# A cross-attention kernel whose x and ctx arrive laid out by columns, so that TensorE transposes neither

**Profiler page.** How to read it: one execution, slowest core, us unless ns; L and a number is a source line. 1 busy time by engine, 2 the same in 40 slices (tenths; PEclk the granted TensorE clock), 3 DMA queues, 4 the chain that set the end, 5 groups by cost and what they waited for, 6 DMA issues and landing times.

```text
span 2384.3 us, 55133 instructions
## 1 busy us (share of the span) xinstructions
PE 2240.4 (94%) x18056; PEld 2092.1 (88%) x18056; DVE 1243.1 (52%) x2853; ACT 1356.2 (57%) x4308; POOL 280.4 (12%) x1000
## 2 busy tenths in 40 slices
PE   7899999999999999999999999999999999699999
PEld 6889888888888888888889888888888888589999
DVE  7555555555555555555545555555555555433333
ACT  6566666666666666666656666666666666521111
POOL 0100000000000000000000000000000000033332
PEclk8999999999999999999999999999999999889999
DMA  8566656666666666656666666666665665456665
GB/s 269 95 102 104 107 99 102 107 103 101 103 108 103 101 103 107 102 102 104 92 100 100 101 101 109 104 100 104 107 104 101 102 108 76 85 195 228 231 220 187
DMA packets 180575, 284.80 MB, mean 119 GB/s; under 512 B 13984, under 2 KB 116512, under 8 KB 180288
## 3 DMA queue, kind: packets, MB, share of 16 engines
q1 hardware_dynamic: 171584, 260.23, 59.6%
q10 hardware_dynamic: 8704, 20.97, 2.2%
HBM read 112.72 MB, written 42.60 MB: 65 GB/s over the span
## 4 chain that ended last, share of the span: by engine, by line
PE 84%; DMA 7%; DVE 3%; issue 2%; ACT 2%; SPq 1%; DVEq 0%; ACTq 0%; POOL 0%
PE acc L733 50%; DMA stacked<-qk 7%; PE scoresT L859 6%; PE scores L733 6%; PE scoresT L733 6%; PE pv L813 6%; PE scores L844 5%; PE scoresT L829 3%; PE acc L746 2%; SPq L333 1%; DVE wk_lo L584 1%; ACT qk L462 1%; DVE cT_lo L626 0%; ACT cT_hi L462 0%; DMA x_in<-in_L_xattn_w_out_dram 0%
## 5 line engine op out<-in xcount | busy, mean ns | idle before, releaser
L484 ACT ACTIVATE scores<-scores,neg_max 128x248 f32<-128x248 f32 x1280 | 563.9, 441 | 78.9 <-DVE neg_max L648 74.5
L535 ACT ACTIVATE probsT<-scoresT 128x1024 f32<-128x1024 f32 x320 | 330.9, 1034 | 228.7 <-PE scoresT L859 228.6
L733 PE MATMUL acc<-cT_hi,wk_hi 128*128 128x248 f32 (+1 forms) x1320 | 385.9, 292 | 6.7 <-DVE wk_lo L584 5.0
L733 PE MATMUL acc<-cT_lo,wk_hi 128*128 128x248 f32 (+1 forms) x1320 | 380.3, 288 | 0.0
L733 PE MATMUL acc<-cT_hi,wk_lo 128*128 128x248 f32 (+1 forms) x1320 | 380.0, 288 | 0.0
L648 DVE TENSOR_REDUCE neg_max<-scores 128x4 f32<-128x992 f32 x320 | 377.7, 1180 | 0.0
L733 PE MATMUL acc<-wv_hi,cT_hi 128*128 128x320 f32 x1056 | 340.9, 323 | 0.7 <-DVE xT_lo L601 0.6
L733 PE MATMUL acc<-wv_hi,cT_lo 128*128 128x320 f32 x1056 | 326.6, 309 | 0.0
L733 PE MATMUL acc<-wv_lo,cT_hi 128*128 128x320 f32 x1056 | 326.4, 309 | 0.0
L389 POOL TENSOR_TENSOR shift<-neg_max,logs 128x8 f32<-128x8 f32 x320 | 65.1, 203 | 1806.0 <-ACT logs L499 1806.0
L733 PEld LDWEIGHTS acc<-cT_hi,wk_hi 128*128 128x128 f32 x1320 | 263.1, 199 | 14.1 <-DVE cT_lo L626 6.6
(11 more groups left out here) (93 smaller groups left out, 4379.1 us busy)
## 6 DMA issues: line engine op xcount, KB each, us to landing
stacked<-qk SPq DMA_DIRECT2D x480, 256.0 KB, 5.9
ctx_in<-in_ctx_dram SPq DMA_DIRECT2D x32, 1024.0 KB, 5.0
x_in<-in_x_dram SPq DMA_DIRECT2D x32, 640.0 KB, 6.8
attn_dram<-attnT SPq DMA_DIRECT2D x160, 128.0 KB, 5.9
spare<-in_x_dram SPq DMA_DIRECT2D x32, 640.0 KB, 5.3
out_dram<-spare ACTq DMA_DIRECT2D x32, 640.0 KB, 6.9
x_in<-attn_dram SPq DMA_DIRECT2D x16, 640.0 KB, 7.1
v<-attn_dram SPq DMA_DIRECT2D x16, 640.0 KB, 6.7
```

The lines of the kernel that those rows point to most:

```text
L484: ins = nc.scalar.activation(scores[:, h, 0:TEXT], scores[:, h, 0:TEXT], ACT.Exp, bias=neg_max[:, r, 0, h:h + 1], accum_out=sums[:, r, 0, ...
L535: nc.scalar.activation(probsT[:, t, :, :], scoresT[:, :, :], ACT.Exp).then_inc(probsT_done, 1)
L733: mm = nc.tensor.matmul(to, stationary(s_part, n), moving(m_part, n), start=(n == 0 and s_part == 0 and m_part == 0), stop=(n == blocks - ...
```

**Starting point.**

- profiled execution, span: 2384.3 us (median of the timed runs 2387.87 us)
- PE busy: 2240.4 us, 94%
- DVE busy: 1243.1 us, 52%
- ACT busy: 1356.2 us, 57%
- chain that ended last: PE 84%, DMA 7%, DVE 3%, issue 2%, ACT 2%
- transposes (L746) in that chain: 2%

**Reference program.**

```python
q = heads(x @ w_q); k = heads(text @ w_k); v = heads(text @ w_v)
out_text = merge(softmax(q @ k.T / sqrt(32)) @ v)
k_ip = heads(ip @ w_k_ip); v_ip = heads(ip @ w_v_ip)
out_ip = merge(softmax(q @ k_ip.T / sqrt(32) + mask_ip(boxes)) @ v_ip)
out = (out_text + out_ip) @ w_out + b_out + x
```

**Change tried.** The host lays x, ctx and the image tokens out by columns (`_columns`). They land with the contraction along the partitions; ScalarE makes hi and VectorE lo straight from the landing buffers, x in two parts and ctx in four. The transposes and their acc items are gone, and the acc bank of an item depends on the period's turn. In step 9, x of the next period is split after the q of chunk 4 and ahead of ScalarE's second probabilities and of VectorE's sums; ctx is split at the end of the step, after the k of chunk 4. The loads of the next x and ctx are issued in step 1. On VectorE the q of chunk 0 is finished in step 0 ahead of the copy into stacked; on TensorE k chunk 0 follows the first scoresT of step 1's chunk.

```diff
     WORK = [
-        [("ctxT", 0), ("q", 0), ("ctxT", 1), ("ctxT", 2), ("ctxT", 3)],
+        [("q", 0)],
         [("k", 0)],
...
-        [("q", 4), ("k", 4), ("xT", 0), ("xT", 1), ("xT", 2)],
+        [("q", 4), ("k", 4)],
     ]
-    AHEAD_OF_EXP = [1, 0, 0, 0, 0, 0, 0, 0, 0, 0]
-    AHEAD_OF_LOGS = [3, 1, 0, 1, 0, 1, 0, 1, 0, 1]
-    DVE_WORK = [WORK[0][:-2], WORK[0][-2:] + WORK[1], *WORK[2:-1], WORK[-1][:-1]]
-    AHEAD_OF_SUMS = [1, 2, 0, 1, 0, 1, 0, 1, 0, 1]
+    AHEAD_OF_LOGS = [1, 1, 0, 1, 0, 1, 0, 1, 0, 1]
+    AHEAD_OF_SUMS = [1, 1, 0, 1, 0, 1, 0, 1, 0, 1]
+    X_PARTS = ((0, 3), (3, 5))
+    C_PARTS = ((0, 2), (2, 4), (4, 6), (6, 8))
...
# SyncE, period
-                        if s == 0 and cur and not first(b) and not last(b):
-                            sp.wait_ge(acc_full, item_number(b - 1, ("xT", 2)) + 1)
-                            sp.dma_start(x_in[:, :, :], in_blocks(x[b + 1])).then_inc(x_loaded, 16)
                         if s == 1 and cur and not last(b):
-                            sp.wait_ge(acc_full, item_number(b, ("ctxT", 3)) + 1)
-                            sp.dma_start(ctx_in[:, :, :], in_blocks(ctx[b + 1])).then_inc(ctx_loaded, 16)
+                            sp.wait_ge(x_lo_done, len(X_PARTS) * (b + 1))
+                            sp.dma_start(x_in[:, :, :], x_cols[b + 1]).then_inc(x_loaded, 16)
+                            sp.wait_ge(c_lo_done, len(C_PARTS) * (b + 2))
+                            sp.dma_start(ctx_in[:, :, :], ctx_cols[b + 1]).then_inc(ctx_loaded, 16)
...
# ScalarE
+                def x_leading(b):
+                    act.wait_ge(x_loaded, 16 * (b + 1))
+                    if not first(b):
+                        act.wait_ge(acc_full, item_number(b - 1, ("q", CHUNKS - 1)) + 1)
+                    for at, end in X_PARTS:
+                        nc.scalar.activation(xT_hi[:, at:end, :], x_in[:, at:end, :], ACT.Copy).then_inc(x_hi_done, 1)
+                def ctx_leading(load, items):
+                    act.wait_ge(ctx_loaded, 16 * (load + 1))
+                    if started(items):
+                        act.wait_ge(acc_full, items)
+                    for at, end in C_PARTS:
+                        nc.scalar.activation(cT_hi[:, at:end, :], ctx_in[:, at:end, :], ACT.Copy).then_inc(c_hi_done, 1)
...
-                        for item in items[:AHEAD_OF_EXP[s]]:
-                            split_hi(b, turn, item)
...
-                        for item in items[AHEAD_OF_EXP[s]:AHEAD_OF_LOGS[s]]:
+                        for item in items[:AHEAD_OF_LOGS[s]]:
                             split_hi(b, turn, item)
+                        if s == STEPS - 1 and cur and not last(b):
+                            x_leading(b + 1)
                         if transposed:
                             probabilities(transposed, 1)
                         if got:
                             act.wait_ge(ip_step, 4 * n + 4)
                             nc.scalar.activation(logs[:, r, :, :], sums[:, r, :, :], ACT.Ln).then_inc(logs_done, 1)
                         for item in items[AHEAD_OF_LOGS[s]:]:
-                            if s == 0 and item == items[-1] and prev:
-                                probabilities(chunk_at(b, turn, 1, 7, prev, cur), 0)
                             split_hi(b, turn, item)
-                        if s == 0 and not cur:
+                        if s == STEPS - 1 and cur and not last(b):
+                            ctx_leading(b + 2, item_number(b, ("k", CHUNKS - 1)) + 1)
+                        if s == 0 and prev:
                             probabilities(chunk_at(b, turn, 1, 7, prev, cur), 0)
...
# VectorE (x_rest and ctx_rest subtract part by part, after x_hi_done and c_hi_done)
-                        if s == 0 and prev:
-                            split_lo(b - 1, turn, WORK[-1][-1])
-                        items = DVE_WORK[s] if cur else []
-                        if s < 2:
-                            for item in items[:AHEAD_OF_SUMS[s]]:
-                                split_lo(b, turn, item)
+                        items = WORK[s] if cur else []
...
+                        for item in items[:AHEAD_OF_SUMS[s]]:
+                            split_lo(b, turn, item)
+                        if s == STEPS - 1 and cur and not last(b):
+                            x_rest(b + 1)
                         got = chunk_at(b, turn, s, 6, prev, cur)
...
                         for item in items[AHEAD_OF_SUMS[s]:]:
                             split_lo(b, turn, item)
+                        if s == STEPS - 1 and cur and not last(b):
+                            ctx_rest(b + 2)
...
# TensorE
-                        for blk in range(2 * g, min(2 * g + 2, blocks)):
-                            for t in range(QB):
-                                at = ((blk - 2 * g) * QB + t) * P
-                                mm = nc.tensor.transpose(to[:, at:at + P], source[:, t, blk * P:(blk + 1) * P],
-                                                         ident_sb[:, :])
...
-                    if item == ("q", 0) and not first(b):
-                        late = (acc_free, {DB - 1: item_number(b - 1, ("xT", 2)) + 1})
+                    if item == ("q", 0):
+                        late = (x_lo_done, {at: len(X_PARTS) * b + n + 1 for n, (at, _) in enumerate(X_PARTS)})
                     if item == ("k", 0):
-                        late = (acc_free, {2 * g: item_number(b, ("ctxT", g)) + 1 for g in range(4)})
+                        late = (c_lo_done, {at: len(C_PARTS) * (b + 1) + n + 1 for n, (at, _) in enumerate(C_PARTS)})
```

More of the change, by code:

```diff
@@ L41, in started, with decoupled_cross_attention @@
     return not isinstance(count, int) or count > 0
-def decoupled_cross_attention(nc, x, ctx, boxes, w_q, w_k, w_v, w_k_ip, w_v_ip, w_out, b_out, grid, ident,
-                              key_rows, out):
+def decoupled_cross_attention(nc, x, boxes, w_q, w_k, w_v, w_k_ip, w_v_ip, w_out, b_out, x_cols, ctx_cols, ip_cols,
+                              grid, ident, key_rows, out):
     B, S, D = x.shape
-    C = ctx.shape[2]
-    DB, CB = D // P, C // P
+    DB, CB = x_cols.shape[2], ctx_cols.shape[2]
     DH = D // HEADS
@@ L63, in decoupled_cross_attention @@
     assert ROWS + DH == P and SHIFTS + 2 * IP == DH
-    assert QB == 2 and DH == 32 and S == 256 and D % P == 0 and C % P == 0 and B % 2 == 0
+    assert QB == 2 and DH == 32 and S == 256 and D % P == 0 and B % 2 == 0
     WORK = [
-        [("ctxT", 0), ("q", 0), ("ctxT", 1), ("ctxT", 2), ("ctxT", 3)],
+        [("q", 0)],
         [("k", 0)],
@@ L88, in decoupled_cross_attention @@
     HI_ITEMS = sum(item[0] != "v" for item in ORDER)
-    SETUP = ([("ctxT", g) for g in range(4)] + [("k_ip", c) for c in range(CHUNKS)] + [("xT", g) for g in range(3)]
-             + [("v", tb, half) for half in range(2) for tb in range(QB)])
+    X_PARTS = ((0, 3), (3, 5))
+    C_PARTS = ((0, 2), (2, 4), (4, 6), (6, 8))
+    SETUP = [("k_ip", c) for c in range(CHUNKS)] + [("v", tb, half) for half in range(2) for tb in range(QB)]
     SETUP_HI = sum(item[0] != "v" for item in SETUP)
@@ L94, in decoupled_cross_attention @@
     RING = 3
-    assert ITEMS % RING == 0
+    assert len(SETUP) % RING == 0
     ROWS_K_IP, ROWS_V_IP, ROWS_Q = CB, 2 * CB, 2 * CB + DB
     ROWS_K, ROWS_V = ROWS_Q + CB, ROWS_Q + 2 * CB
-    SETUP_WORK = [*[("i", i) for i in range(4)]]
-    for item, rows in ((4, 10), (5, 13), (6, 16), (7, 18), (8, 19), (9, 19), (10, 19), (11, 20), (12, 25), (13, 29)):
+    SETUP_WORK = []
+    for item, rows in ((0, 8), (1, 11), (2, 14), (3, 17), (4, 20)):
         SETUP_WORK += [("r", r) for r in range(sum(kind == "r" for kind, _ in SETUP_WORK), rows)] + [("i", item)]
-    SETUP_WORK += [("i", 14), ("i", 15)]
+    SETUP_WORK += [("r", 20), ("x", 0), ("r", 21), ("r", 22), ("r", 23), ("i", 5)]
+    SETUP_WORK += [("r", 24), ("r", 25), ("r", 26), ("r", 27), ("i", 6), ("r", 28), ("i", 7), ("i", 8)]
     assert (CB, DB) == (8, 5)
@@ L111, in item_number, with bank @@
         return len(SETUP) + ITEMS * b + ORDER.index(item)
-    def bank(item):
-        return (len(SETUP) + ORDER.index(item)) % RING
+    def bank(turn, item):
+        return (ITEMS * turn + ORDER.index(item)) % RING
     def hi_count(b, item):
@@ L180, in decoupled_cross_attention @@
         wv_hi, wv_lo = sb("wv_hi", [P, CB, D], F32R), sb("wv_lo", [P, CB, D], F32R)
-        x_in = sb("x_in", [P, QB, D])
-        ctx_in = sb("ctx_in", [P, QB, C])
+        x_in = sb("x_in", [P, DB, S])
+        ctx_in = sb("ctx_in", [P, CB, S])
         xT_hi, xT_lo = sb("xT_hi", [P, DB, S], F32R), sb("xT_lo", [P, DB, S], F32R)
@@ L207, in decoupled_cross_attention @@
         wo_hi, wo_lo = wq_hi, wq_lo
-        wo_stage = ([ctx_in[:, :, :].rearrange("p t c -> p (t c)")[:, n * D:(n + 1) * D] for n in range(3)]
-                    + [x_in[:, n, :] for n in range(2)])
-        attn_in = [x_in[:, :, :].rearrange("p t d -> p (t d)"), v[:, :, :].rearrange("p t d -> p (t d)")]
```

(118 more changed lines are left out.)

**Predicted.** TensorE, busy for 94% of the span, was taken to bound the kernel. 1.9 us at each of 31 turns added 59 us, loop returns gave back about 10: 2388 + 49 = 2437 us, range 2355 to 2485 us.

**After the run.** Change in run time: +3.2%.

The changed kernel takes 2463.78 us (median of 4 runs, 2462.27 to 2466.59) where the kernel before takes 2388.29 us (4 runs): the ratio is 1.0322, with a 95% interval of 1.0305 to 1.0338. It is 75.5 us slower, on the predicted side and inside the predicted range.

What follows compares the result with a forecast made beforehand.

Steps and rivals of the forecast that it cites:

- The 132 us of transposes and 57 us of waits ahead of them: At the turn between batches: they mostly fill the wait for transfers into stacked; all on the path would give 2199 us.
- x's split ahead of k's puts the transfers 1.3 us later: At the turn: x's two subtractions, about 1.65 us, and the sums delay k's split and the transfers by 1.3 us.
- Behind the transfers, q's lower half and the copy come ahead of scoresT and k chunk 0: At the turn: both now precede scoresT, with k chunk 0 after that; about 0.6 us more than before.
- Returns of the loop: Loop returns that fall into the turn's wait give back about 10 us, a guess without a row.
- the wait that hides the transposes: At the turn: TensorE's wait for the three transfers into stacked and q's split, which the transposes were said to fill.
- the first term: At each turn: k's split and the transfers come 1.3 us later because x is split first.
- the second: At each turn, behind the transfers: q's lower half and the copy ahead of scoresT, about 0.6 us more.

**Why the prediction was right.**

The main cause: at each turn from one batch to the next TensorE waits for a chain that runs through three transfers, and the change put VectorE's copy into stacked behind that chain, as the second instruction after q's split. With this copy alone put back ahead of q the changed kernel took 2375.6 us in place of 2463.8, and TensorE's wait for the copy fell from 88.8 to 1.3 us. That is the whole loss and 10 us more: in the old order, being rid of 132 us of transposes is worth 10 us of 2386. The longer waits also went with TensorE's clock at half for a while at each turn: with matmuls that nobody reads put into the waits, and nothing else changed, it took 2413.3 us. The two effects overlap, since shorter waits also spare clock (0.948 mean granted clock with the copy put back, 0.929 in the changed kernel), so the 88 and 50 us do not add up, and the two together were not tried.

Point by point:

- *The 132 us of transposes and 57 us of waits ahead of them are mostly not on the path.* Right. The kernel before with 19 of its 26 transposes a batch left out took 2397.0 us against 2386.0: slower. In the changed kernel TensorE's busy time fell by 60 us only, and its two waits at the turns came to 112 + 87.5 us, where the kernel before had 56.6 us ahead of transposes.
- *x's split ahead of k's puts the transfers 1.3 us later.* Right in kind, too large: k's split began 6.12 us after q of chunk 4 began on TensorE in place of 5.24, and q's split, behind the transfers, 15.41 in place of 14.48, so 0.9 us. (The program loops over three periods at a time and returns to the loop's head in 9 turns; these are medians of the other turns.) From k's split to q's it took 9.2 us before and 9.3 after, so the load of ctx, now issued beside the transfers together with x's, delayed them by 0.1 us at most. As a cause that could be undone it is weak: with x's split moved behind k's, the kernel took 2481.1 us, because x and ctx together then delayed the next scores by 0.81 us, and because turns with a loop return grew by 2.3 us for a reason that stays open.
- *Behind the transfers, q's lower half and the copy come ahead of scoresT and k chunk 0: about 0.6 us more.* This is the term that was mis-sized, and it is the main cause. In turns without a loop return the whole turn grew by 29.98 - 27.54 = 2.44 us, 0.93 of it ahead of q's split, so 1.5 us behind it. From q's split to k chunk 0 it went from 1.66 to 3.18 us, through q's lower part, the copy of 1.23 us and scoresT.
- *The clock.* It was not in the sum. k chunk 0 and the scoresT ahead of it ran at 1.2 GHz for a part of the turn: four matmuls of scoresT took 1.23 us in place of 0.67, and the granted clock of the stretch was 0.69 in place of 0.84. In the kernel before k chunk 0 had waited for pieces of ctx as well, so this loss hides in an unchanged length of that step.
- *Returns of the loop give back about 10 us.* Wrong: the 9 turns with a return grew from 28.21 to 31.56 us, by 3.35 us where the others grew by 2.44. A return cost 0.67 us over another turn in the kernel before, 1.6 us in the changed one, and 3.65 us in it with the copy put back.

The forecast was 2388 + 59 - 10 = 2437 us. By what the trace shows the turns alone gave 30 x 2.72 = 81.6 us. The direction and the wait that hides the transposes were reasoned and shown; that the sum came within 27 us is in part luck, since the first term was 0.4 us a turn too large and the second 0.9 us too small, the clock was left out, and the returns had the wrong sign.

The Trainium skill, "Perfetto Trace Analysis", Per-instruction lifecycle (Tensor Engine Instruction), says that VectorE and ScalarE take their instructions strictly in the order of their list. This trace agrees: VectorE was idle for 4.76 us with the copy behind an instruction that waited, and moving it ahead was worth 88 us.

**What to carry to other kernels.**

Before work is taken off the busiest engine, look at what ends its wait at that place: if it is a chain through transfers, the work fills a wait, and what counts is which instructions stand behind the chain on each engine. When one part of an engine's list is rewritten, compare it with the old order instruction by instruction: one independent instruction that slips behind a waiting one can cost more than the removed work was worth (here 88 us against 10). On TensorE count a new wait of some microseconds at its own length plus the half clock that may follow it.

**What the runs showed of the hardware.**

TensorE's clock made idle time dear. In one turn, with idle times of 3.25 and 4.01 us, the mean granted clock was 0.70 in the 4.7 us that hold the second and 0.69 in the 6.5 us behind it, and filling both waits with useless matmuls took 50.5 us off the kernel. The Trainium skill, "TensorE: Matmul & The Clock Gate", Part 1, says that TensorE's clock is gated to half, 1.2 GHz, when it has been idle, and comes back when it is busy; the trace agrees: its two levels are 1 and 0.5, and the mean behind the waits is 1.00 with the waits filled and 0.69 with them unfilled.

Leaving work out can also cost time: the kernel before with 19 transposes a batch fewer was 0.55% slower.

The return of the loop every third period shows as idle time on VectorE for which the profile has no cause, 37.6 us over 9 returns in the changed kernel and 49.0 us with the same instructions and x's split moved; what sets its length was not tried.
